# Attention of the expert layers: queries and keys written and fetched apart, from SyncE's queue; first steps in another order; exponentials one head at a time

## The chip, the cores and the metric

One NeuronCore of a Trainium2 chip runs the whole program, a chain of eight layers over 8 sequences of 512 tokens with 128 features, which stay in SBUF between layers. The metric is the device time of one execution in microseconds; the median of the runs counts. PE is TensorE, DVE VectorE, ACT ScalarE, POOL GpSimd, SP SyncE.

## What is computed

The change lies in the attention that stands ahead of the experts. It runs twice in a program (layers 6 and 8).

```
x = x + _L1_ffn_ref(_layernorm(x, axis=-1), wq, wk, wv, wo, ...)
...
h = x + _attention(_rmsnorm(x, g1), wq, wk, wv, wo)
y = h + _moe(_rmsnorm(h, g2), w_router, wg, wu, wd)
...
q = q * cos + _rotate_half(q) * sin        # 16 heads of 8 features
k = k * cos + _rotate_half(k) * sin
scores = jnp.einsum('bhqd,bhkd->bhqk', q, k) * scale
scores = jnp.where(causal, -jnp.inf, scores)
attn = jax.nn.softmax(scores, axis=-1)
out = jnp.einsum('bhqk,bhkd->bhqd', attn, v)
```

## The kernel before

`attention_stage` writes out every engine's program by hand: there is no scheduler, each engine takes its instructions in the order written, and semaphores order the engines against each other. The 16 heads are 8 pairs (p, or t in the loops over pairs), 4 quads of two pairs, and 2 halves of 64 partitions (e) in which the two heads of a pair stand.

Queries and keys are exact to more than bf16: `split` (POOL) cuts each into three bf16 parts, `write_parts` (SP) writes six combinations of parts for each half to `scratch` in DRAM, and `load_stacks` (ACT's queue) fetches them back as `stack`, in which each pair of heads has 48 rows in each half, queries (i = 0) beside keys (i = 1). One short bf16 product over 48 rows then gives the exact score.

A sequence s goes through these steps:
- `normed_row` (POOL), `turn_rows` (PE transposes), `take_turned` (ACT), `project` (PE, four products: queries, rotated queries, keys, rotated keys), `turn_products` (DVE, times cosine and sine), `split`, `write_parts`, `load_stacks`.
- `query_rows` (PE) gives the scores by query, `row_max` (DVE, L1331) their largest; `split_max`, `turn_max`, `take_max` and `send_max` bring the maxima of a quad into two further rows of `stack`, by four small DMAs.
- `key_rows` (PE, L1693) gives the scores by key with the maximum subtracted, into the two PSUM banks of `p_score`, one for each head; `weigh` (ACT, L1522) takes the exponential of both banks in one instruction; `mask` (POOL, L1442) clears what lies in the future; `sums` (PE, L1718) multiplies with the values.

Each pair has three units u of 512, 512 and 256 columns a head. `query_rows` runs four pairs ahead of `key_rows`: at pairs 0 to 3 of s it works on pairs 4 to 7 of s, at pairs 4 to 7 on pairs 0 to 3 of s+1. So the stack of s+1 must be there at the head of pair 4 of s, where PE waits on `stack_ready`. The parts of s+1 are finished by POOL at units (0, 0) to (0, 2) of s, SP writes both halves after `send_max(s, 1)`, and ACT waits for all twelve writes at (1, 2), between two exponentials, to issue the fetch. At the start of a stage POOL also clears `stack`'s rows of ones and `vals` (L1400 to L1403), PE waits for all four counts of `set_up`, and sequence 1's transposes and products come after the first four pairs of `query_rows`.

```
act.wait_ge(score_done, unit(s, p, u))
nc.scalar.activation(weights[:, p % SLOTS, :, FLAT[u]:FLAT[u] + USED[u]], p_score[:, :, 0:USED[u]],
                     ACT.Exp, scale=SCALE).then_inc(weight_ready, 1)
```

## Time and profile before

| | us |
|---|---|
| median of 3 runs (lowest to highest) | 3486.18 (3483.22 to 3491.31) |
| profiled execution, its own time | 3484.32 |
| its span | 3482.5 |
| PE busy | 2637.7 (76%) |
| DVE busy | 2211.2 (63%) |
| ACT busy | 1517.6 (44%) |
| POOL busy | 737.8 (21%) |

Times are positions in the span. A busy share is an average over eight layers with different limits, so it says little on this change; the stage windows and the waits of one stage are read instead. "Idle before" names what ended an engine's idle time, as inferred from semaphores.

### The profile page before, as it was taken

How to read it: one execution, taken by the hardware profiler on the slowest of the kernel's cores; microseconds unless marked ns; L12 is line 12 of the kernel's file. 1: busy time of each engine (PE TensorE's matmuls, PEld its weight loads, DVE VectorE, ACT ScalarE, POOL GpSimd, SP SyncE). 2: the span in 40 equal slices, each digit the busy share in tenths (PEclk: the TensorE clock that was granted, in tenths of full speed). 3: DMA queues.
4: the chain of work that ended last, by engine and by line, in shares of the span. 5: the costliest groups of instructions: out<-in, count | busy, mean ns of one | idle time of the engine just before them, and what ended most of it. 6: DMA issues, size and time to landing. Idle time of an engine off the chain costs nothing. (4 is left out here: it accounts for less than half of the span.)

```text
span 3482.5 us, 57709 instructions
## 1 busy us (share of the span) xinstructions
PE 2637.7 (76%) x19328; PEld 1539.0 (44%) x19328; DVE 2211.2 (63%) x6876; ACT 1517.6 (44%) x2337; POOL 737.8 (21%) x1110
## 2 busy tenths in 40 slices
PE   5886977774979999944777769946777277776896
PEld 2333645553634444421222347835666122222785
DVE  4345856667866676645766746667777467665664
ACT  2433533332545555531544546633343045445564
POOL 0000000000000000004555445320000255453643
PEclk9897999997999999975887869967776578887898
DMA  2000000000000000043233103310000142330233
GB/s 96 0 0 0 0 1 0 0 0 1 0 1 1 0 0 0 0 148 73 51 61 74 38 23 101 88 29 0 0 0 0 37 74 51 61 74 2 83 94 86
DMA packets 110657, 117.38 MB, mean 34 GB/s; under 512 B 14352, under 2 KB 102416, under 8 KB 108304
## 3 DMA queue, kind: packets, MB, share of 16 engines
q1 hardware_dynamic: 100240, 73.18, 7.7%
q10 hardware_dynamic: 2048, 25.17, 4.6%
q0 software_dynamic: 8192, 16.79, 1.7%
q8 instruction: 97, 1.59, 0.2%
q14 instruction: 80, 0.66, 0.1%
HBM read 60.82 MB, written 53.74 MB: 33 GB/s over the span
## 5 line engine op out<-in xcount | busy, mean ns | idle before, releaser
L1331 DVE CUSTOM_DVE_ANT_0 bank<-bank,late 128x512 f32<-128x512 f32 (+3 forms) x1024 | 473.4, 521 | 253.5 <-PE bank L1652 251.3
L1522 ACT ACTIVATE attn_weights<-bank 128x1024 f32<-128x1024 f32 (+1 forms) x384 | 338.8, 882 | 328.3 <-PE bank L1693 252.9
L1409 POOL TENSOR_SCALAR attn_xr<-x,attn_outer_mean_var,attn_outer_rstd 128x128 f32<-128x128 f32 x64 | 50.8, 797 | 1542.8 <-DVE attn_outer_rstd L294 1542.8
L1442 POOL TENSOR_SCALAR_AFFINE_SELECT attn_weights<-attn_weights 128x256 f32<-128x256 f32 x512 | 203.2, 410 | 377.4 <-ACT attn_weights L1522 373.2
L1693 PE MATMUL bank<-attn_stack 50*128 50x512 bf16 (+3 forms) x1024 | 154.4, 340 | 139.7 <-ACT attn_weights L1522 139.0
L1718 PE MATMUL bank<-attn_weights,attn_vals 128*32 128x512 f32 (+3 forms) x2048 | 238.8, 572 | 7.0 <-POOL attn_weights L1442 3.9
L1652 PE MATMUL bank<-attn_stack 48*128 48x512 bf16 (+3 forms) x1024 | 156.8, 348 | 109.1 <-DMA attn_stack<-attn_scratch 94.2
L1101 ACT ACTIVATE taylor_weights<-bank,consts 128x1024 f32<-128x1024 f32 (+1 forms) x192 | 176.3, 969 | 111.7 <-PE bank L1161 111.7
L1038 DVE SCALAR_TENSOR_TENSOR taylor_weights<-taylor_weights,early 128x1024 f32<-128x1024 f32 (+1 forms) x192 | 191.7, 1039 | 6.3 <-ACT taylor_weights L1101 2.5
L1051 DVE RECIPROCAL taylor_den<-taylor_den 128x512 f32<-128x512 f32 x32 | 107.3, 3353 | 124.7 <-ACT taylor_den L1107 124.7
L2030 DVE TENSOR_TENSOR moe_prod<-bank,moe_gate 128x384 f32<-128x384 f32 x184 | 102.5, 557 | 128.2 <-ACT moe_gate L2133 125.1
L2095 POOL DMA_INDIRECT moe_picked<-slot_rows_out,moe_slot x128 | 122.6, 958 | 170.8 <-DMA slot_rows_out<-moe_result 131.0
L2223 PE MATMUL bank<-late,moe_prodT 128*128 x1104 | 154.2, 275 | 2.6 <-ACT moe_prodT L2137 2.6
L1652 PEld LDWEIGHTS bank<-attn_stack 48*128 48x128 bf16 x1024 | 45.5, 99 | 239.2 <-DMA attn_stack<-attn_scratch 98.9
L1169 PE MATMUL bank<-taylor_weights,taylor_vals 128*32 128x512 f32 (+3 forms) x2048 | 151.1, 435 | 0.0
L1331 DVE DVE_READ_ACCUMULATOR2_ANT attn_biggest<- 128x1 f32 x1024 | 143.9, 141 | 0.0
L2223 PEld LDWEIGHTS bank<-late,moe_prodT 128*128 128x128 f32 x1104 | 137.9, 191 | 8.5 <-issue 4.5
L2086 POOL DMA_INDIRECT slot_rows_in<-moe_hr,moe_slot x128 | 124.8, 975 | 59.8 <-issue 43.9
L1693 PEld LDWEIGHTS bank<-attn_stack 50*128 50x128 bf16 x1024 | 46.0, 100 | 201.1 <-ACT attn_weights L1522 162.6
L2137 ACT COPY moe_prodT<-bank 128x384 f32<-128x384 f32 x184 | 88.1, 479 | 101.5 <-PE bank L2232 99.2
L2199 PE MATMUL bank<-expert_parts,moe_parts 128*128 x368 | 121.9, 331 | 1.8 <-ACT moe_parts L2127 1.1
L2200 PE MATMUL bank<-expert_parts,moe_parts 128*128 x368 | 121.3, 330 | 0.0
(442 smaller groups left out, 6011.8 us busy)
## 6 DMA issues: line engine op xcount, KB each, us to landing
attn_stack<-attn_scratch ACTq DMA_DIRECT2D x32, 768.0 KB
attn_scratch<-attn_parts SPq DMA_DIRECT2D x64, 192.0 KB
moe_xin<-slot_rows_in SPq DMA_DIRECT2D x184, 64.0 KB
slot_rows_out<-moe_result SPq DMA_DIRECT2D x184, 64.0 KB
attn_scratch<-attn_parts SPq DMA_DIRECT2D x64, 128.0 KB
attn_scratch<-attn_parts SPq DMA_DIRECT2D x64, 64.0 KB
attn_stack<-attn_max_rows SPq DMA_DIRECT2D x256, 2.0 KB
slot_rows_in<-zero SPq DMA_DIRECT2D x2, 1984.0 KB, 20.1
```

The costliest lines, as they stand in the source:

```text
L1038: nc.vector.scalar_tensor_tensor(part(n, side, b), part(n, side, b), 0.5, causal(b), ALU.add, ALU.mult).then_inc(weight_ready, 1)
L1101: nc.scalar.activation(part(n, side, b), k.psum[:, 2 * side:2 * side + 2, 0:USED[b]], ACT.Square, bias=k.const(4.0 / 32.0 ** 0.5), scale=C ...
L1169: last = mm(bank[32 * g:32 * g + 32, j * P:512], stationary(j, n * GROUP + g), weights[:, n % 2, g, FLAT[b] + c:FLAT[b] + c + 512 - j * P] ...
L1331: last = nc.vector.tensor_tensor_reduce(rows[:, e, c:c + n], rows[:, e, c:c + n], w("attn_future")[:, 512 - n:512], -1.0, 3e38, ALU.add, A ...
L1442: last = nc.gpsimd.affine_select(own, own, [[0, 2], [1, P]], ALU.is_ge, 0.0, base=0, channel_multiplier=-1)
L1522: nc.scalar.activation(weights[:, p % SLOTS, :, FLAT[u]:FLAT[u] + USED[u]], p_score[:, :, 0:USED[u]], ACT.Exp, scale=SCALE).then_inc(weigh ...
L1652: last = mm(rows[:, e, c:c + (i + 1) * P], stack[own, b, p, 0, i * P:(i + 1) * P], stack[own, b, p, 1, 0:(i + 1) * P], start=True, stop=True)
L1693: last = mm(p_score[:, e, c:c + 512 - j * P], stack[own, b, p, 1, j * P:(j + 1) * P], stack[own, b, p, 0, j * P:512], start=True, stop=True)
L1718: last = mm(p_sum[32 * c:32 * c + 32, j * P:512], vals[:, j * HEADS + h, (1 - e_of_rows) * VW:(3 - e_of_rows) * VW], weights[:, (2 * m + c ...
L2086: nc.gpsimd.indirect_dma_start(out=rows_in[part][:, :], out_offset=at, in_=hr[:, row, :], in_offset=None).then_inc(sent[part], 16)
L2095: nc.gpsimd.indirect_dma_start(out=picked[:, n, row % PLACES, :], out_offset=None, in_=rows_out[part][:, :], in_offset=at).then_inc(fetche ...
L2223: ins = mm(p_down[:, 0:P], prodT[:, i % 2, m * P:(m + 1) * P], w("moe_wd")[:, bass.ds(owners[i] + m * P, P)], start=(m == 0), stop=(m == H ...
```

## The change

- `stack` and `scratch` have queries and keys apart: `stack[:, s % 2, n, pair, :]`, n = 0 the queries, 1 the keys. A fetch moves one n: two DMAs, one for each half of the partitions.
- The fetches leave ACT's queue: `load_stack` on SP waits for `written[n]` and issues. SP's order in a sequence is now: maxima of quad 1, queries' fetch for s+1, keys' writes, keys' fetch, the other maxima, and at the end the queries' writes for s+2.
- POOL's `split` of the queries of s+2 is finished within s, at (7, 0); the keys' last three steps stay at (0, 0) to (0, 2) of s+1.
- First steps: DVE clears `stack` and `vals`, and splits sequence 0's keys; ACT writes them (`write_first_keys`); sequence 0's first two pairs are fetched ahead of the others; transposes and products of sequence 1 come ahead of the first `query_rows`; PE waits only for the identity.
- `weigh` takes one exponential for each head, `key_rows` runs head by head, and each head has its own count of `score_done` and `weight_ready`.

```diff
-        stack = sb("stack", [P, 2, PAIRS, 2, 512], BF16)
+        stack = sb("stack", [P, 2, 2, PAIRS, 512], BF16)
...
+                def clear():
+                    for n in range(2):
+                        nc.vector.memset(stack[:, n, 1, :, :].bitcast(F32), BOTH_ONES).then_inc(set_up, 1)
+                    nc.vector.memset(vals[:, :, :], 0.0).then_inc(vals_cleared, 1)
+                    dve.wait_ge(vals_cleared, 1)
+                    nc.vector.memset(vals[:, :, VW + D:VW + D + 1], 1.0).then_inc(set_up, 1)
+
+                def split_first_keys():
+                    dve.wait_ge(qk_read, 4)
+                    rest, own = qk[:, 1, :], parts[:, 1, :, :]
+                    step = Steps(dve, first_split, 0, 4)
+                    step(nc.vector.tensor_tensor(rest, rest, turned[:, 1, :], ALU.add))
+                    step(nc.vector.tensor_copy(own[:, 0, :], rest))
+                    step(nc.vector.tensor_tensor(rest, rest, own[:, 0, :], ALU.subtract))
+                    step(nc.vector.tensor_copy(own[:, 1, :], rest))
+                    nc.vector.tensor_tensor(own[:, 2, :], rest, own[:, 1, :], ALU.subtract).then_inc(part_ready[1], 1)
+                    step.end()
+
+                clear()
                 turn_products(0, 0, 0, 2)
                 turn_products(0, 1, 0, 2)
+                split_first_keys()
                 outer.statistics(dve, 1)
+                turn_products(1, 0, 0, 2)
+                turn_products(1, 1, 0, 2)
...
-                def load_stacks(s):
-                    for n in range(2):
-                        act.wait_ge(written[n], (s + 1) * PART_DMAS * 16)
+                def write_first_keys():
+                    act.wait_ge(part_ready[1], 1)
                     for e in range(2):
-                        nc.scalar.dma_start(stack[64 * e:64 * e + ROWS, s % 2, :, :, :].rearrange("p n i c -> p (n i c)"),
-                                            scratch[s % 2, e].rearrange("j (d n) i c -> (j d) (n i c)", n=PAIRS)).then_inc(stack_ready[s % 2], 16)
+                        own = parts[64 * e:64 * e + 64, 1, :, :]
+                        for slot, count in PLACES:
+                            nc.scalar.dma_start(scratch[0, 1, e, slot:slot + count, :, :].rearrange("j r c -> r j c"), own[:, 0:count, :]).then_inc(written[1], 16)
...
-                    act.wait_ge(score_done, unit(s, p, u))
-                    nc.scalar.activation(weights[:, p % SLOTS, :, FLAT[u]:FLAT[u] + USED[u]], p_score[:, :, 0:USED[u]],
-                                         ACT.Exp, scale=SCALE).then_inc(weight_ready, 1)
+                    for e in range(2):
+                        act.wait_ge(score_done, 2 * unit(s, p, u) - 1 + e)
+                        nc.scalar.activation(weights[:, p % SLOTS, e, FLAT[u]:FLAT[u] + USED[u]], p_score[:, e, 0:USED[u]],
+                                             ACT.Exp, scale=SCALE).then_inc(weight_ready, 1)
...
+                def load_stack(s, n, first, last, landed):
+                    sp.wait_ge(written[n], (s + 1) * PART_DMAS * 16)
+                    if s < 2:
+                        sp.wait_ge(set_up, 3)
+                    else:
+                        sp.wait_ge(score_done, 2 * unit(s - 2, PAIRS - 1, UNITS - 1))
+                    for e in range(2):
+                        sp.dma_start(stack[64 * e:64 * e + ROWS, s % 2, n, first:last, :].rearrange("p n c -> p (n c)"),
+                                     scratch[s % 2, n, e].rearrange("j (d n) c -> (j d) n c", n=PAIRS)[:, first:last, :].rearrange("p n c -> p (n c)")).then_inc(landed, 16)
...
                     send_max(s, 1)
                     if front(s + 1):
-                        for n in range(2):
-                            write_parts(s + 1, n)
+                        load_stack(s + 1, 0, 0, PAIRS, stack_ready[(s + 1) % 2])
+                        write_parts(s + 1, 1)
+                        load_stack(s + 1, 1, 0, PAIRS, stack_ready[(s + 1) % 2])
                     for m in range(2, QUADS):
                         send_max(s, m)
                     if s + 1 < SEQS:
                         send_max(s + 1, 0)
+                    if front(s + 2):
+                        write_parts(s + 2, 0)
...
-                    if n > 1:
-                        pe.wait_ge(weight_ready, n - 1)
-                    for j, c in BY_KEYS[u]:
-                        for e in range(2):
+                    for e in range(2):
+                        if n > 1:
+                            pe.wait_ge(weight_ready, 2 * (n - 1) - 1 + e)
+                        for j, c in BY_KEYS[u]:
```

On SP, in a sequence in the middle of a stage, the queue before reads as follows; the maxima of four quads are 16 small DMAs, and the three shapes of write come twice for the queries and twice for the keys.

```order
L1592 DMA attn_stack<-attn_max_rows 2x512 x16
L1584 DMA attn_scratch<-attn_parts 64x3x512
L1584 DMA attn_scratch<-attn_parts 64x2x512
L1584 DMA attn_scratch<-attn_parts 64x512
```

Now it reads, from the maxima of quad 1 on (the first three writes are the keys', the last three the queries' of the sequence after next, each coming twice):

```order
L1605 DMA attn_stack<-attn_max_rows 2x512 x4
L1614 DMA attn_stack<-attn_scratch 48x4096 x2
L1597 DMA attn_scratch<-attn_parts 64x3x512
L1597 DMA attn_scratch<-attn_parts 64x2x512
L1597 DMA attn_scratch<-attn_parts 64x512
L1614 DMA attn_stack<-attn_scratch 48x4096 x2
L1605 DMA attn_stack<-attn_max_rows 2x512 x12
```

The two fetches stand on either side of the keys' writes, and the maxima of quads 2 and 3 and of the next quad 0 stand behind the second fetch.

On DVE, at the start of a stage after the first statistics, before:

```order
L1323 TENSOR_TENSOR attn_qk<-bank,late 128x512
L1323 TENSOR_TENSOR attn_turned<-bank,late 128x512
L272 BN_STATS attn_outer_stats<-x 128x6 x28
L294 TENSOR_TENSOR attn_outer_rstd<-attn_outer_rstd 128x28
L1331 ISA bank,attn_biggest<-bank,late 128x512
```

and now (the pair of products comes twice before the split and twice after the statistics):

```order
L1364 MEMSET attn_stack 128x2048 x2
L1365 MEMSET attn_vals 128x3072
L1324 TENSOR_TENSOR attn_qk<-bank,late 128x512
L1324 TENSOR_TENSOR attn_turned<-bank,late 128x512
L1373 TENSOR_TENSOR attn_qk<-attn_qk,attn_turned 128x512
L1374 CAST attn_parts<-attn_qk 128x512
L1377 TENSOR_TENSOR attn_parts<-attn_qk,attn_parts 128x512
L272 BN_STATS attn_outer_stats<-x 128x6 x28
L294 TENSOR_TENSOR attn_outer_rstd<-attn_outer_rstd 128x28
L1324 TENSOR_TENSOR attn_qk<-bank,late 128x512
L1332 ISA bank,attn_biggest<-bank,late 128x512
```

The clears and the keys' split stand ahead of the second statistics, and sequence 1's products ahead of the first row maxima.

## Rows read from the trace of the kernel before

**Rows 1.** Stage windows; columns in the first line.

```profile
core 0: us, PE busy (x) PEld busy (x) DVE busy (x) ACT busy (x) POOL busy (x), PEclk, DMA share, GB/s
1555.00:2031.00 476.00, 324.82 (x2496) 120.97 (x2496) 301.07 (x1249) 211.83 (x273) 231.99 (x404) 0.77 0.30 58
2722.00:3201.00 479.00, 324.64 (x2493) 121.06 (x2494) 300.61 (x1248) 211.82 (x273) 232.03 (x404) 0.78 0.29 54
```

**Rows 2.** Waits of the first attention stage: total us, times, longest.

```profile
PE bank L1652 <- DMA attn_stack<-attn_scratch: 46.5, 8, 27.1
...
ACT attn_weights L1522 <- DMA attn_scratch<-attn_parts: 37.5, 7, 7.4
```

**Rows 3.** Timeline around sequence 1: start, us, engine, line, [idle before, releaser].

```profile
1679.40 1.02 ACT L1522 ACTIVATE attn_weights<-bank 128x1024 f32<-128x1024 f32 x1 [0.63 <-PE bank L1693]
...
1683.28 8.96 SPq L1584 DMA_DIRECT2D attn_scratch<-attn_parts  x12
...
1684.39 1.16 POOL L1433 TENSOR_TENSOR attn_parts<-attn_qk,attn_parts 128x512 bf16<-128x512 f32 x1
...
1694.13 0.78 ACTq L1505 DMA_DIRECT2D attn_stack<-attn_scratch  x2
1695.02 1.02 ACT L1522 ACTIVATE attn_weights<-bank 128x1024 f32<-128x1024 f32 x1 [6.31 <-DMA attn_scratch<-attn_parts]
...
1707.13 0.39 PE L1652 MATMUL bank<-attn_stack 48*128 48x512 bf16 x2 [2.54 <-DMA attn_stack<-attn_scratch]
...
1730.30 1.02 ACT L1522 ACTIVATE attn_weights<-bank 128x1024 f32<-128x1024 f32 x1 [0.63 <-PE bank L1693]
```

**Rows 4.** Windows: writes, fetch, and the work after it; columns as in rows 1.

```profile
1684.00:1694.10 10.10, 6.28 (x44) 1.98 (x40) 7.70 (x33) 3.62 (x5) 5.42 (x9) 0.66 0.68 156
1694.10:1707.10 13.00, 7.53 (x60) 3.36 (x60) 5.62 (x23) 6.33 (x8) 6.30 (x12) 0.74 0.79 122
1707.10:1730.30 23.20, 19.74 (x160) 6.89 (x164) 18.63 (x74) 12.86 (x17) 12.10 (x23) 0.93 0.01 3
```

**Rows 5.** The page's DMA issues: count, KB each.

```profile
attn_stack<-attn_scratch ACTq DMA_DIRECT2D x32, 768.0 KB
```

**Rows 6.** Timeline of the first steps of the first stage.

```profile
1560.81 3.14 POOL L1409 TENSOR_SCALAR attn_xr<-x,attn_outer_mean_var,attn_outer_rstd 128x128 f32<-128x128 f32 x4 [1100.40 <-DVE attn_outer_rstd L294]
1563.90 3.54 POOL L1400 MEMSET attn_stack<- 128x2048 f32 x2
1567.39 2.65 POOL L1401 MEMSET attn_vals<- 128x3072 f32 x1
...
1570.59 1.08 PE L239 MATMUL bank<-resident,attn_xr 128*128 128x128 f32 x4 [49.03 <-POOL attn_vals L1403]
...
1578.95 0.69 DVE L1323 TENSOR_TENSOR attn_turned<-bank,late 128x512 f32<-128x512 f32 x1 [0.19 <-PE bank L1634]
1579.56 5.50 DVE L272 BATCH_NORM_STATS2 attn_outer_stats<-x 128x6 f32<-128x128 f32 x28
...
1591.19 3.13 POOL L1409 TENSOR_SCALAR attn_xr<-x,attn_outer_mean_var,attn_outer_rstd 128x128 f32<-128x128 f32 x4 [3.92 <-DVE attn_outer_rstd L294]
...
1606.78 0.70 DVE L1331 CUSTOM_DVE_ANT_0 bank<-bank,late 128x512 f32<-128x512 f32 x1 [15.69 <-PE bank L1652]
...
1628.13 1.02 ACT L1522 ACTIVATE attn_weights<-bank 128x1024 f32<-128x1024 f32 x1 [6.33 <-PE bank L1693]
```

**Rows 7.** A clear on DVE in another layer: ns min/median/max.

```profile
L543 DVE MEMSET ffn_hz<- x2: 272/272/272, 311.4 to 843.0; 128x256 f32 x2
```

**Rows 8.** ACT's groups by shape, first stage: busy us, mean ns, idle before.

```profile
L1522 ACT ACTIVATE attn_weights<-bank 128x1024 f32<-128x1024 f32 x128 | 131.2, 1025 | 122.9 <-PE bank L1693 85.2 <-DMA attn_scratch<-attn_parts 37.5
L1522 ACT ACTIVATE attn_weights<-bank 128x512 f32<-128x512 f32 x64 | 38.2, 596 | 39.6 <-PE bank L1693 39.6
```

**Rows 9.** ACT's timeline in the last sequence, after its row maxima.

```profile
2008.65 1.03 ACT L1522 ACTIVATE attn_weights<-bank 128x1024 f32<-128x1024 f32 x1
...
2010.16 1.02 ACT L1522 ACTIVATE attn_weights<-bank 128x1024 f32<-128x1024 f32 x1 [0.49 <-PE bank L1693]
```

More of the change, by code:

```diff
@@ L1432, in split @@
                         if at == 4:
-                            nc.gpsimd.tensor_tensor(parts[:, n, 2, :], rest, parts[:, n, 1, :], ALU.subtract).then_inc(part_ready, 1)
+                            nc.gpsimd.tensor_tensor(parts[:, n, 2, :], rest, parts[:, n, 1, :], ALU.subtract).then_inc(part_ready[n], 1)
                             step.end()
-                steps = {(s, n): Steps(pool, pool_step[n], s, 4) for s in range(SEQS) for n in range(2)}
+                steps = {(s, n): Steps(pool, pool_step[n], s - n, 4) for s in range(SEQS) for n in range(2)}
                 def mask(s, p, u):
-                    pool.wait_ge(weight_ready, unit(s, p, u))
+                    pool.wait_ge(weight_ready, 2 * unit(s, p, u))
                     for j, c in BY_KEYS[u]:
@@ L1448, in _ @@
                         normed_row(s, t)
-                    if s == 0:
-                        clear()
-                    for n in range(2):
+                    for n in range(s + 1):
                         split(s, n, 0, 5)
@@ L1549, in _ @@
                                 take_max(s, 1)
-                            if at == (1, 2) and front(s + 1):
-                                load_stacks(s + 1)
                             if at == (0, 2):
@@ L1583, in write_parts @@
                                 rows = own[:, 0:count, :]
-                            sp.dma_start(scratch[s % 2, e, slot:slot + count, :, n, :].rearrange("j r c -> r j c"), rows).then_inc(written[n], 16)
+                            sp.dma_start(scratch[s % 2, n, e, slot:slot + count, :, :].rearrange("j r c -> r j c"), rows).then_inc(written[n], 16)
                 def send_max(s, m):
@@ L1591, in send_max @@
                             at = 4 * r + 2 * part
-                            sp.dma_start(stack[row:P:64, s % 2, 2 * m + r, 0, :], max_rows[at:at + 2, m % 2, :]).then_inc(max_sent[m % 2], 16)
+                            sp.dma_start(stack[row:P:64, s % 2, 0, 2 * m + r, :], max_rows[at:at + 2, m % 2, :]).then_inc(max_sent[m % 2], 16)
+                def load_stack(s, n, first, last, landed):
[7 more added lines that the diff above has]
+                                     scratch[s % 2, n, e].rearrange("j (d n) c -> (j d) n c", n=PAIRS)[:, first:last, :].rearrange("p n c -> p (n c)")).then_inc(landed, 16)
+                write_parts(0, 0)
                 for n in range(2):
-                    write_parts(0, n)
+                    load_stack(0, n, 0, FIRST_PAIRS, first_pairs)
+                for n in range(2):
+                    load_stack(0, n, FIRST_PAIRS, PAIRS, stack_ready[0])
+                write_parts(1, 0)
                 send_max(0, 0)
@@ L1599, in _ @@
                     if front(s + 1):
-                        for n in range(2):
-                            write_parts(s + 1, n)
+                        load_stack(s + 1, 0, 0, PAIRS, stack_ready[(s + 1) % 2])
+                        write_parts(s + 1, 1)
+                        load_stack(s + 1, 1, 0, PAIRS, stack_ready[(s + 1) % 2])
                     for m in range(2, QUADS):
@@ L1610, in _ @@
                 mm = nc.tensor.matmul
-                pe.wait_ge(set_up, 4)
+                pe.wait_ge(set_up, 1)
                 def turn_rows(s):
@@ L1615, in turn_rows @@
                     if s == 1:
[L1616 removed]
+                        pe.wait_ge(qk_read, 3)
                     if s > 1:
@@ L1651, in query_rows @@
                             own = slice(64 * e, 64 * e + ROWS)
-                            last = mm(rows[:, e, c:c + (i + 1) * P], stack[own, b, p, 0, i * P:(i + 1) * P], stack[own, b, p, 1, 0:(i + 1) * P],
+                            last = mm(rows[:, e, c:c + (i + 1) * P], stack[own, b, 0, p, i * P:(i + 1) * P], stack[own, b, 1, p, 0:(i + 1) * P],
                                       start=True, stop=True)
@@ L1750, in _ @@
                 project(0, 0, 4)
+                turn_rows(1)
+                project(1, 0, 4)
                 for p in range(4):
```

66 lines of the change are left out of this document (30 added, 36 removed).

## The prediction

> **What bounds the kernel now.** I read the stage windows first: the two attention stages last 476.0 and 479.0 us, 955 of 3482.5, no engine is busy throughout (PE 325, DVE 301, ACT 212, POOL 232 us in the first), and nothing outside them is touched [rows 1]. So the question is what each stage waits for. The waits of the first stage name it: PE waited 46.5 us for the fetch of `stack`, 27.1 of it once at the start, and ACT waited 37.5 us, seven times, for the writes to `scratch` [rows 2].
>
> One sequence in the timeline shows how these hang together. Let T be its first exponential, 1679.40. SP issues the twelve writes for the next sequence from 1683.28 in 8.96 us (0.75 each); POOL finished the keys' last part at 1685.55, T+6.15; ACT stands 6.31 us until the writes have landed, issues the fetch at 1694.13, and PE's row product at the head of pair 4 starts only at 1707.13, T+27.7, 13.0 us after the issue, having waited 2.54. The next sequence's T is 1730.30, 23.2 us after that, a period of 50.9 [rows 3]. The chain is therefore: parts ready, write, fetch, pair 4, and then work. Between issue and use the DMA engines were 0.79 busy, 10.3 of 13.0 us, leaving 2.7 for issue and landing; after pair 4 they are idle, and DVE is busy 18.6 of 23.2 us, so that last stretch is work and not waiting [rows 4]. The fetch is two transfers of 768 KB [rows 5].
>
> **The sum, part by part.** All against the profiled execution, 3484.32 us; the median of the runs is 3486.18, 1.86 above it.
>
> *Fetch in two halves, on SP.* Bytes are unchanged; their place is not. The queries' parts are now written at the end of the previous sequence, and their half is fetched from about T+5. What stays on the chain is the keys' half. Their parts are still ready at T+6.15, since POOL does the same last steps at the same units. Lower bound, nothing in front: six writes, 4.5 us of issue, and 1.9 from last issue to landing (1692.24 to 1694.13), T+12.6 [rows 3]. More likely the queries' fetch stands in front on the same engines: it starts near T+5.6, moves for 5.1 (half of 10.3), the keys' writes move for 3.4 more (half of the twelve writes' 6.9, which is 0.68 of 10.1 us [rows 4]), and 0.6 of landing gives T+14.7. Then the keys' fetch: 0.15 + 2.7 + 5.1. PE starts pair 4 at T+20.5 to T+22.7 instead of T+27.7. I take a gain of 4.5 rather than 5.0, because PE will have waited longer there: pairs 1 to 3 no longer lose ACT's 6.31, so PE is ready at T+27.7−6.31−2.54 = T+18.9 and stands about 4 us. The stretch before pair 4 shows what standing costs: a granted clock of 0.74 with such waits in it, 0.93 after [rows 4], so PE restarts at 1.2 GHz as it does today. Bounds: 7.2 if nothing is in front; 0 if a half costs 7.6 us of transfer instead of 5.1. Seven transitions in a stage: 31.5 us.
>
> The halves are 384 KB, and the first ones 96 KB. The Trainium skill (DMA: Bandwidth & Descriptors, section Bandwidth) speaks against cutting transfers up: it lists 6.15 us for 1 MB and 0.95 us for 64 KB, and recommends at least 1 MiB. Read as a fixed part, that is about 0.6 us a transfer by estimate, some 8 us less gain over fourteen transitions; the trace of before has no small fetch to show it.
>
> Behind SP's new waits stand the maxima: `send_max` of quads 2 and 3 now queues after the keys' fetch. Quad 2 is first used by pair 4's scores, right after the same fetch, so it costs nothing while it lands with it, and some tenths if later.
>
> *First steps.* POOL's rows are ready at 1563.95, but its clears (3.54 and 2.65 us) hold PE until 1570.59 [rows 6], because PE waits for all of `set_up`. On DVE these clears take 7.6 us at most (28 times the 256-column 272 ns [rows 7]) and end by 1568.3, when the first product would now be ready (DVE's first, four before the statistics, moves by 6.6). So 6.6 us earlier. The keys' split goes to DVE: five operations of at most 0.69 each (its product of that size [rows 6]), 3.45 us, set in front of the statistics, which move from 1579.56 to about 1576.5, 3.1 earlier [rows 6]. The queries' split runs beside it on POOL. Then comes the reordering: sequence 1's rows leave POOL at 1594.32 − 3.1 = 1591.2, its transposes and products take the 9.1 us that sequence 0's took (1570.59 to the statistics), and DVE's row maxima start at 1600.3 instead of 1606.8. The fetch must be there by then: the parts are ready at 1576.5, twelve writes on two queues and their transfer end near 1586, and even a whole fetch of 13.0 is in by 1599. The row maxima of four pairs then take 15 us, as before, and the first exponential follows directly, at 1615.5; before, sequence 1's products stood between, and it came at 1628.13 [rows 6]. Gain 12.5 us a stage; bounds 6.5 (the fetch is late) and 16.
>
> *Exponentials head by head.* A unit of 1024 columns costs ACT 1025 ns, one of 512 costs 596: two halves are 0.17 us more. The third unit's 256-column halves lie between 0.3 and 0.6, so 0 to 0.6 more; I take 0.17 there too, since the fixed part is the same. That is 384 × 0.17 = 65 us of ACT [rows 8]. Against it: between two units ACT now waits 0.49 us for PE [rows 9], and with head 0's bank free early PE fills it while ACT does head 1, which takes that wait away: 1.51 us from start to start becomes 1.19. This pays only where ACT and PE alternate alone, in the last sequence after its row maxima (twelve units, about 3 us) and a little elsewhere; in most pairs DVE sets the pace. On PE the second unit's four products, now head by head, lose half of their overlap, some 0.1 us. Net gain 4.5 us a stage, bounds −5 and 12.
>
> The Trainium skill (ScalarE: Activation LUTs, Rules for kernel authors) budgets about 0.3 us for each ACTIVATE plus 0.83 ns an element. By it the 384 more would cost 115 us of ACT, not 65; the rows disagree with that price, and the sum goes by the rows.
>
> Sum: 2 × (31.5 + 12.5 + 4.5) = 97 us. 3484.3 − 97 = 3387.3, and 3389 beside the median.
>
> **The rivals.**
> - *The fetch is hidden entirely* (the keys' half lands by T+18.9). For it: the DMA engines idle for 23 us of each period [rows 4]. Against it: even with nothing in front the chain gives T+20.5. Gain 8.8 a transition: 2 × (61.6 + 12.5 + 4.5) = 157, 3329 us.
> - *The chain keeps its length*: the queries' fetch pushes the keys' writes back by as much as the shorter fetch saves. For it: writes and fetches use the same engines. Only 2 × 17 = 34 us remain, 3452.
> - *ACT becomes the bound.* All 65 us end on the path and the handshake gains nothing: 3389 + 9 + 65 = 3463. Against it: ACT is busy 12.9 of 23.2 us after pair 4 [rows 4]. By the Trainium skill's price for ACTIVATE it would be 3513, slower than before.
> - *Slower: SP's one queue serializes.* If a half costs what the whole does now (10.3 us of transfer, a cost by rows of `stack` and not by bytes), the chain is T+5.6+10.3+3.4+0.6+0.15+2.7+10.3 = T+33.0, 5.3 later at each of fourteen transitions, +74, less the 34: 3526. It decides from a half of 8.9 us up; at 7.6 the transitions give nothing. For it: the trace shows no smaller fetch. Against it: the twelve writes, smaller pieces of the same bytes, need 6.9 us of the DMA engines and not more than the fetch's 10.3 [rows 4].
>
> **How the numbers follow.** Forecast 0.60, hidden 0.14, same length 0.14, ACT 0.07, SP 0.05. The range reaches from just under the first rival, 3325, to just over the second, 3455, and leaves out the last two. A measurement of this kernel can tell about 0.2%, 7 us, from no change. The first three cases are faster by more, and most of the fourth: 0.91. Within 0.2%: 0.03, slower: 0.06.
>
> **What would show it.** Right: ACT's waits for `attn_scratch` are gone; the keys' fetch is issued near T+15 and PE starts pair 4 near T+23 still waiting for it some 4 us; the period is 46 to 47 us; the first exponential comes 55 us after POOL's first row instead of 67.3; ACT is busy some 32 us more in each stage. Wrong: PE starts pair 4 with no wait for `attn_stack` (first rival), the keys' writes land at T+20 (second), ACT shows no idle time before exponentials (third), or a half's transfer takes over 7.6 us (fourth).

## The result, and the profile after

The changed kernel takes 3352.87 us (median of 4 runs, 3350.08 to 3354.80) against 3484.70 of the kernel before (4 runs beside it): a ratio of 0.9624, 95% interval 0.9598 to 0.9650. That is 132 us less where 97 were forecast. The profiled execution took 3350.08 us, with a span of 3348.3.

The stage windows come first (columns as in [rows 1]). Both stages now fit into 415 us, where they took 476 and 479. From POOL's first row to ACT's next table load they last 403.5 and 410.7 us (471.6 and 475.6 before), 133 us less, and the two spans differ by 134: the whole gain lies in the two stages.

```profile
1555.00:1970.00 415.00, 316.37 (x2500) 121.88 (x2500) 320.71 (x1289) 225.85 (x468) 222.84 (x399) 0.85 0.29 66
2655.00:3070.00 415.00, 317.47 (x2496) 122.15 (x2496) 314.78 (x1254) 224.07 (x464) 220.35 (x395) 0.84 0.28 62
```

The waits of the first stage, as in [rows 2] (total us, times, longest): ACT's waits for `attn_scratch` are gone, and PE waits five times for the fetch instead of eight, 3.2 us at most (in the second stage six times, 15.8 us in all).

```profile
ACT attn_weights L1535 <- PE bank L1725: 88.6, 101, 4.8
...
DVE bank L1332 <- PE bank L1684: 49.9, 70, 2.3
...
PE bank L1725 <- ACT attn_weights L1535: 20.9, 43, 0.9
...
PE bank L1684 <- DMA attn_stack<-attn_scratch: 10.9, 5, 3.2
```

The timeline around sequence 1, to be set beside [rows 3]. T is now 1659.67. POOL ends the keys' last part at 1667.05 (T+7.4), SP writes at once, issues the keys' fetch at T+13.7, and PE starts pair 4 at T+20.9 where it was T+27.7. The next T is 1701.75, a period of 42.1 instead of 50.9.

```profile
1659.67 1.09 ACT L1535 ACTIVATE attn_weights<-bank 128x512 f32<-128x512 f32 x2 [1.14 <-PE bank L1725]
...
1664.72 1.49 SPq L1614 DMA_DIRECT2D attn_stack<-attn_scratch  x2
...
1665.89 1.16 POOL L1447 TENSOR_TENSOR attn_parts<-attn_qk,attn_parts 128x512 bf16<-128x512 f32 x1
...
1667.08 3.95 SPq L1597 DMA_DIRECT2D attn_scratch<-attn_parts  x6
...
1673.41 0.78 SPq L1614 DMA_DIRECT2D attn_stack<-attn_scratch  x2
...
1680.54 0.39 PE L1684 MATMUL bank<-attn_stack 48*128 48x512 bf16 x2 [1.09 <-DMA attn_stack<-attn_scratch]
...
1701.75 1.08 ACT L1535 ACTIVATE attn_weights<-bank 128x512 f32<-128x512 f32 x2 [0.73 <-PE bank L1725]
```

The first steps, beside [rows 6]: PE's transposes wait for POOL's rows and for no clear; the keys' split on DVE ends at 1576.6; sequence 1's products keep DVE waiting 7.44 us; the first exponential comes 56.4 us after POOL's first row (67.3 before).

```profile
1559.59 3.14 POOL L1423 TENSOR_SCALAR attn_xr<-x,attn_outer_mean_var,attn_outer_rstd 128x128 f32<-128x128 f32 x4 [1100.41 <-DVE attn_outer_rstd L294]
...
1562.88 1.08 PE L239 MATMUL bank<-resident,attn_xr 128*128 128x128 f32 x4 [42.55 <-POOL attn_xr L1423]
...
1571.79 1.36 DVE L1373 TENSOR_TENSOR attn_qk<-attn_qk,attn_turned 128x512 f32<-128x512 f32 x1
...
1573.70 1.21 POOL L1447 TENSOR_TENSOR attn_parts<-attn_qk,attn_parts 128x512 bf16<-128x512 f32 x1
...
1573.93 1.52 DVE L1375 TENSOR_TENSOR attn_qk<-attn_qk,attn_parts 128x512 f32<-128x512 f32 x1
...
1575.95 0.69 DVE L1377 TENSOR_TENSOR attn_parts<-attn_qk,attn_parts 128x512 bf16<-128x512 f32 x1
...
1582.92 3.60 SPq L1614 DMA_DIRECT2D attn_stack<-attn_scratch  x8
...
1595.50 0.69 DVE L1324 TENSOR_TENSOR attn_qk<-bank,late 128x512 f32<-128x512 f32 x1 [7.44 <-PE bank L1664]
...
1599.66 0.69 DVE L1332 CUSTOM_DVE_ANT_0 bank<-bank,late 128x512 f32<-128x512 f32 x1
...
1615.96 1.09 ACT L1535 ACTIVATE attn_weights<-bank 128x512 f32<-128x512 f32 x2 [4.77 <-PE bank L1725]
```

ACT's exponentials by shape, beside [rows 8] (busy us, mean ns):

```profile
L1535 ACT ACTIVATE attn_weights<-bank 128x512 f32<-128x512 f32 x256 | 139.0, 596 | 59.9 <-PE bank L1725 59.5
L1535 ACT ACTIVATE attn_weights<-bank 128x256 f32<-128x256 f32 x128 | 44.0, 381 | 30.5 <-PE bank L1725 29.1
```

### The profile page after: what moved, and what is told of

It is laid out like the page before. It is cut to its first block and busy times, and to the rows that moved or that the text cites. A ratio compares the mean times of both kernels' runs of the same rounds, so it can differ in the third digit from the quotient of the medians.

```text
span 3348.3 us, 58153 instructions
## 1 busy us (share of the span) xinstructions
PE 2619.5 (78%) x19328; PEld 1539.6 (46%) x19328; DVE 2239.6 (67%) x6894; ACT 1543.2 (46%) x2721; POOL 714.4 (21%) x1092
## 5 line engine op out<-in xcount | busy, mean ns | idle before, releaser
L1535 ACT ACTIVATE attn_weights<-bank 128x512 f32<-128x512 f32 (+1 forms) x768 | 363.5, 524 | 187.8 <-PE bank L1725 184.3
L1423 POOL TENSOR_SCALAR attn_xr<-x,attn_outer_mean_var,attn_outer_rstd 128x128 f32<-128x128 f32 x64 | 50.9, 797 | 1561.3 <-DVE attn_outer_rstd L294 1561.3
L1725 PE MATMUL bank<-attn_stack 50*128 50x512 bf16 (+3 forms) x1024 | 185.5, 325 | 52.4 <-ACT attn_weights L1535 42.5
L1750 PE MATMUL bank<-attn_weights,attn_vals 128*32 128x512 f32 (+3 forms) x2048 | 211.1, 513 | 3.1 <-DVE attn_turned L1324 3.1
L2231 PE MATMUL bank<-expert_parts,moe_parts 128*128 x368 | 121.9, 331 | 2.2 <-ACT moe_parts L2159 1.7
L2232 PE MATMUL bank<-expert_parts,moe_parts 128*128 x368 | 121.2, 329 | 0.0
L2233 PE MATMUL bank<-expert_parts,moe_parts 128*128 x368 | 120.8, 328 | 0.0
```

What stands on the lines that cost most here:

```text
L1535: nc.scalar.activation(weights[:, p % SLOTS, e, FLAT[u]:FLAT[u] + USED[u]], p_score[:, e, 0:USED[u]], ACT.Exp, scale=SCALE).then_inc(weigh ...
L1725: last = mm(p_score[:, e, c:c + 512 - j * P], stack[own, b, 1, p, j * P:(j + 1) * P], stack[own, b, 0, p, j * P:512], start=True, stop=True)
L1750: last = mm(p_sum[32 * c:32 * c + 32, j * P:512], vals[:, j * HEADS + h, (1 - e_of_rows) * VW:(3 - e_of_rows) * VW], weights[:, (2 * m + c ...
L2231: mm(bank[:, 0:HIDDEN], parts[:, i % 4, 0, :], k.expert_parts[:, 0, bass.ds(at, HIDDEN)], start=True, stop=False)
L2232: mm(bank[:, 0:HIDDEN], parts[:, i % 4, 0, :], k.expert_parts[:, 1, bass.ds(at, HIDDEN)], start=False, stop=False)
L2233: return mm(bank[:, 0:HIDDEN], parts[:, i % 4, 1, :], k.expert_parts[:, 0, bass.ds(at, HIDDEN)], start=False, stop=True)
```

## The experiments

Two theories stood at the start. A: the 35 us beyond the forecast come from the transitions between sequences. B: they come from the heads. The table has every run; "first exp." is the time from POOL's first row to T of sequence 0, the periods are those from T to T, all in the first stage of the profiled execution. A ratio's interval is some ±0.002, 7 us, and that of a difference between two kernels some 10 us, so only larger differences are read. The second stage of the same profile can give a mean period that is 1 to 2 us different (43.7 in the changed kernel, 42.9 with half maxima), so tenths between these means say little.

| kernel | median us | ratio to before, 95% | first exp. | first period | mean of 7 periods |
|---|---|---|---|---|---|
| before | 3484.70 | | 67.3 | 51.3 | 50.6 |
| changed | 3352.87 | 0.9624 (0.9598 to 0.9650) | 56.4 | 43.7 | 42.6 |
| heads joined | 3355.85 | 0.9616 (0.9601 to 0.9631) | 56.1 | 41.5 | 43.0 |
| heads only | 3479.39 | 0.9973 (0.9963 to 0.9983) | 67.4 | 52.7 | 50.8 |
| fetches together | 3378.16 | 0.9689 (0.9675 to 0.9704) | 56.3 | 41.0 | 44.6 |
| old first steps | 3381.33 | 0.9700 (0.9685 to 0.9715) | 64.2 | 50.1 | 44.0 |
| keys' fetch on ACT | 3396.59 | 0.9728 (0.9709 to 0.9747) | 56.4 | 44.6 | 45.6 |
| all late, on SP | 3439.61 | 0.9848 (0.9829 to 0.9866) | 56.4 | 50.1 | 49.4 |
| keys' fetch in two parts | 3347.89 | 0.9593 (0.9575 to 0.9610) | 56.3 | 43.6 | 42.1 |
| early keys | 3350.23 | 0.9595 (0.9575 to 0.9615) | 56.8 | 40.6 | 43.2 |
| old order of sequence 1 | 3353.54 | 0.9619 (0.9596 to 0.9641) | 50.0 | 50.4 | 44.0 |
| clears on POOL | 3367.98 | 0.9660 (0.9637 to 0.9683) | 62.8 | 44.0 | 43.6 |
| two parts, half maxima | 3317.04 | 0.9518 (0.9495 to 0.9541) | 51.9 | 40.7 | 40.9 |
| two parts, sequence 1 between | 3333.16 | 0.9559 (0.9532 to 0.9586) | 50.4 | 40.2 | 42.0 |

### The heads, taken out and put in alone

```diff
-                    for e in range(2):
-                        act.wait_ge(score_done, 2 * unit(s, p, u) - 1 + e)
-                        nc.scalar.activation(weights[:, p % SLOTS, e, ...
+                    act.wait_ge(score_done, unit(s, p, u))
+                    nc.scalar.activation(weights[:, p % SLOTS, :, ...
```

> The changed kernel with one exponential for each unit again (both heads in one instruction, one count of score_done and weight_ready, products of a unit alternating between heads); fetches and first steps stay changed. Theory A (the 35 us beyond the forecast come from the transitions; the heads give the forecast's 4.5 us a stage): 5 to 12 us slower than the changed kernel, 3358 to 3365 us, and each period of the first stage 0.3 to 0.8 us longer than 42 to 43.7. Theory B (the heads give the surplus, in every pair, because PE no longer waits for a whole unit's exponential): 30 us slower or more, 3383 us and up, periods longer by 2 us or more. Theory C (ACT's additional instructions cost more than the handshake gives): faster than the changed kernel, below 3348.

The second run puts the opposite edit into the kernel before.

> The kernel before with nothing but the exponentials head by head. If the heads act alone (theory A), 0 to 10 us faster than before, 3475 to 3486 us: the chain over the fetch still sets each period of 51 us and takes back what PE saves ahead of pair 4, and only the last sequence and the stretch after pair 4 keep it. Theory B: 30 us faster or more, 3455 or less. Theory C: slower than before, 3490 or more.

Joined, the changed kernel cannot be told from itself (3 us slower by the medians, 3 faster by the ratios), so the 5 to 12 us of theory A are not seen there either; alone in the kernel before, the heads give 0.27% (0.17 to 0.37), about 9 us. Theory B falls: the surplus is in the transitions. So does C.

### The fetch: which part of the chain was worth what

```diff
-                        load_stack(s + 1, 0, 0, PAIRS, stack_ready[(s + 1) % 2])
                         write_parts(s + 1, 1)
+                        load_stack(s + 1, 0, 0, PAIRS, stack_ready[(s + 1) % 2])
                         load_stack(s + 1, 1, 0, PAIRS, stack_ready[(s + 1) % 2])
```

> The changed kernel with the queries' fetch issued behind the keys' writes, directly ahead of the keys' fetch, so that both halves land together; all else stays, SP's queue included. If the part of the fetch that stands behind the keys' writes sets the period (the forecast's chain): the keys' fetch is issued near T+14 and pair 4 starts 10 to 12 us later, near T+24.5 to T+26 instead of T+20.7, so 3.8 to 5.3 us at each of fourteen transitions, 53 to 75 us slower than the changed kernel, 3406 to 3428. If leaving ACT's queue was what counted and the fetch is hidden by DVE's work (rival): under 20 us slower, below 3373.

About 23 us slower, between the two. The timeline of this run in sequence 1 (T is 1656.16):

```profile
1663.02 3.92 SPq L1597 DMA_DIRECT2D attn_scratch<-attn_parts  x6
...
1667.04 2.56 SPq L1614 DMA_DIRECT2D attn_stack<-attn_scratch  x4
...
1678.60 0.61 PE L1684 MATMUL bank<-attn_stack 48*128 48x512 bf16 x2 [2.04 <-DMA attn_stack<-attn_scratch]
```

The expectation let the queries' fetch wait for the keys' writes to land. It doesn't: it goes out at 1667.04, as the last write is issued, and the whole takes 15.6 us from the keys' first write to pair 4, against 13.5 in the changed kernel. These 2.1 us cost 1.9 a period, so the chain still sets the pace when it gets longer. The run also prices what stands in front of the keys' writes: from their first write to their fetch it takes 5.9 us in the mean of sequences 1 to 6 (first stage), and 6.8 in the changed kernel, where the queries' fetch stands in front.

```diff
                         load_stack(s + 1, 0, 0, PAIRS, stack_ready[(s + 1) % 2])
                         write_parts(s + 1, 1)
-                        load_stack(s + 1, 1, 0, PAIRS, stack_ready[(s + 1) % 2])
...
+                            if at == (1, 2) and front(s + 1):
+                                act.wait_ge(written[1], (s + 2) * PART_DMAS * 16)
+                                for e in range(2):
+                                    nc.scalar.dma_start(stack[64 * e:64 * e + ROWS, (s + 1) % 2, 1, :, :] ...
```

> The changed kernel with only the keys' fetch given back to ACT's queue, which waits for the keys' writes between two exponentials at unit (1, 2), as it did before for both; queries' fetch, writes and first steps stay changed. If ACT's standing still was a cost of its own: ACT gets there near T+9 and stands until the keys have landed near T+13.7, so pairs 1 to 3 end some 4.5 us later, PE comes to pair 4 near T+23 with the fetch in, and the period grows by 2.3 to 4 us: 32 to 56 us slower than the changed kernel, 3385 to 3409. If the stall only fills time in which PE would wait at pair 4 anyway (rival): under 10 us slower, below 3363.

36 us by the ratio: ACT's standing still is a cost of its own. In sequence 1 of this run (T is 1660.63) ACT stands 4.08 us, and PE starts pair 4 at 1685.79, T+25.2, with no wait for the fetch at all.

```profile
1674.99 0.78 ACTq L1566 DMA_DIRECT2D attn_stack<-attn_scratch  x2
1675.88 1.08 ACT L1535 ACTIVATE attn_weights<-bank 128x512 f32<-128x512 f32 x2 [4.08 <-DMA attn_scratch<-attn_parts]
...
1685.79 0.38 PE L1688 MATMUL bank<-attn_stack 48*128 48x512 bf16 x2
```

```diff
-                        load_stack(s + 1, 0, 0, PAIRS, stack_ready[(s + 1) % 2])
-                        write_parts(s + 1, 1)
-                        load_stack(s + 1, 1, 0, PAIRS, stack_ready[(s + 1) % 2])
+                        for n in range(2):
+                            write_parts(s + 1, n)
+                        sp.wait_ge(written[1], (s + 2) * PART_DMAS * 16)
+                        for n in range(2):
+                            load_stack(s + 1, n, 0, PAIRS, stack_ready[(s + 1) % 2])
...
-                    if front(s + 2):
-                        write_parts(s + 2, 0)
```

> The changed kernel with writes and fetches of a sequence in the order of before, but from SP's queue: queries' and keys' writes behind the maxima of quad 1, a wait until all twelve have landed, then both fetches. Nothing waits on ACT. If the length of the chain is what counts: twelve writes land near T+15 to T+16, the whole fetch takes 11.5 to 13 more, pair 4 starts near T+27 to T+28, and the period is 48.5 to 50: 3437 to 3455 us, little better than the kernel before apart from its first steps. If leaving ACT's queue was the gain (rival): period at most 46, 3400 us or less.

As the chain's theory said: pair 4 starts at T+27.3 (T is 1668.16), and the period is 49.4. Leaving ACT's queue alone, with the chain as long as before, gives 1.2 us a period (1.6 in the second stage).

```profile
1673.10 8.90 SPq L1597 DMA_DIRECT2D attn_scratch<-attn_parts  x12
1683.82 1.70 SPq L1614 DMA_DIRECT2D attn_stack<-attn_scratch  x4
...
1695.49 0.61 PE L1683 MATMUL bank<-attn_stack 48*128 48x512 bf16 x2 [7.34 <-DMA attn_stack<-attn_scratch]
```

### What sets the pace once the fetch is in time

```diff
-                        load_stack(s + 1, 1, 0, PAIRS, stack_ready[(s + 1) % 2])
+                        load_stack(s + 1, 1, 0, FIRST_PAIRS, first_pairs[(s + 1) % 2])
+                        load_stack(s + 1, 1, FIRST_PAIRS, PAIRS, stack_ready[(s + 1) % 2])
```

> The changed kernel with the keys' fetch of every sequence cut in two, pairs 0 and 1 first (96 KB a half), the other six behind it; PE waits for the first part at pair 0 and for the rest at pair 2. If the fetch still ends the wait at pair 4 (PE waited 10.9 us there in the first stage, 1.1 to 3.2 at a time, and a lengthening of 2.1 us in the run with both fetches together cost 1.9 a period): that wait goes, pair 4 starts near T+18.5, 1.0 to 2.3 us a transition: 14 to 32 us faster than the changed kernel, 3321 to 3339. If DVE, busy 36 of 42.6 us, is what sets the period (rival): within 6 us of it, 3347 to 3359.

The second way to the same end finishes the keys' split a sequence earlier:

```diff
                                 if at == (6, 0):
-                                    split(s + 2, 0, 1, 2)
+                                    split(s + 2, 0, 1, 3)
...
                                 if at == (7, 1):
-                                    split(s + 2, 1, 0, 1)
...
+                                    split(s + 2, 1, 4, 5)
```

> The changed kernel with POOL's split done two steps to a unit, so that the keys' last part is ready at (7, 1) of the sequence before and not at (0, 2), and with the keys' writes sent behind the queries'; both fetches follow the maxima of quad 1 with nothing between them. The whole stack should be in near T+16.5, ahead of PE at T+18.5: PE's waits for the fetch go, 14 to 32 us faster than the changed kernel, 3321 to 3339. Rival (DVE sets the period): within 6 us, 3347 to 3359. Rival (POOL's masks come late behind two steps of split, and sums wait for them): slower than the changed kernel.

With two parts PE's waits for the fetch are gone from the first stage (with early keys 2.5 us are left), and yet the gain is 5 us by the medians or 11 by the ratios, within the intervals, where 14 to 32 were expected. In part the wait has only moved. SP sends quad 2's maxima behind the keys' fetch, and with two parts PE waits for them at pair 4's first scores by key: 7.9 us in the first stage and 15.1 in the second (0.5 and 0.9 in the changed kernel), where the waits for the fetch were 10.9 and 15.8. In sequence 2 (T is 1701.79) ACT has these maxima at 1715.66; SP begins to send them at 1717.98, after the four transfers of the keys' fetch (the fifth transfer of that row belongs to quad 3).

```profile
PE bank L1727 <- DMA attn_stack<-attn_max_rows: 7.9, 6, 3.2
...
1715.09 0.57 ACT L1530 CAST attn_max_rows<-bank 8x512 bf16<-8x512 f32 x1 [0.59 <-PE bank L1715]
...
1716.22 1.71 SPq L1615 DMA_DIRECT2D attn_stack<-attn_scratch  x4
1717.98 8.15 SPq L1606 DMA_DIRECT2D attn_stack<-attn_max_rows  x5
...
1723.43 0.39 PE L1727 MATMUL bank<-attn_stack 50*128 50x512 bf16 x2 [1.17 <-DMA attn_stack<-attn_max_rows]
```

With early keys the waits for maxima are 8.8 and 4.8 us: from sequence 1 on SP sends those of quad 1 behind twelve writes, from T+7.4 to T+8.5 on in the first stage. Such waits count in the transitions that have them. Over sequences 0 to 5 of both stages, in the changed kernel and in the one with two parts, a period in which PE waits 0.4 us or less for SP's transfers lasts 41.7 to 42.7 us, one with 2.1 us or more 43.5 to 44.4. No run sends quad 2's maxima ahead of the keys' fetch, so what their place costs is not taken apart. Whose work makes up the 42 us that are left, the next run asks (the maxima of half the columns are left out, so DVE has less to do):

```diff
-nc.vector.tensor_tensor_reduce(rows[:, e, c:c + n], rows[:, e, c:c + n], w("attn_future")[:, 512 - n:512], ...
+nc.vector.tensor_tensor_reduce(rows[:, e, c:c + n // 2], rows[:, e, c:c + n // 2], w("attn_future")[:, 512 - n:512 - n // 2], ...
```

> The kernel with the keys' fetch in two parts, and DVE's row maxima taken over the first half of each block's columns only (the maxima of the other half are left out of the computation), so that DVE has some 12 us less work in each sequence; PE, ACT, POOL and the DMAs do the same as in that kernel. If DVE sets the period of 42.1 us once the fetch is in time: periods of 38 or less, 56 us faster or more, 3292 us or below. If PE and ACT between them set it (PE is busy 36.5 of 42, and its products wait for exponentials): periods of 40.6 or more, at most 21 us faster, 3326 or above.

Windows over the steady part, columns as in [rows 1]; first two parts, then the same with half maxima:

```profile
1660.00:1900.00 240.00, 208.30 (x1785) 81.74 (x1783) 205.92 (x821) 157.97 (x326) 155.47 (x281) 0.92 0.36 81
```

```profile
1660.00:1900.00 240.00, 213.15 (x1806) 83.26 (x1807) 152.07 (x848) 161.16 (x333) 153.78 (x283) 0.92 0.33 76
```

DVE falls from 206 to 152 us of 240, a quarter less, and the period only from 42.1 to 40.9 (in the second stage from 42.8 to 42.9), while PE rises to 213. So DVE does not set the pace. That PE does, with its handshakes, fits the transitions without waits, but is not shown for the others: PE waits 9.9 and 18.6 us for maxima in this run. The time, 26 us less by the ratios, lies beyond the 21 of that theory, at least in part because the first row maxima also got shorter (first exponential at 51.9, 4.4 earlier in each stage), which the expectation had left out.

### The first steps

DVE's part of the edit:

```diff
-                clear()
                 turn_products(0, 0, 0, 2)
                 turn_products(0, 1, 0, 2)
-                split_first_keys()
                 outer.statistics(dve, 1)
-                turn_products(1, 0, 0, 2)
-                turn_products(1, 1, 0, 2)
```

> The changed kernel with the first steps of the kernel before: POOL clears and splits both, PE waits for all clears, SP writes both and fetches the whole stack, sequence 1's products behind the first row maxima. If the 10.9 us by which the first exponential came earlier go through to the end of the stage: 22 us slower than the changed kernel, 3372 to 3378. If the first transition takes them back (the keys of sequence 1 wait for something else): under 8 us slower, below 3361. If more than the first exponential moved (the second period too): 28 or more.

27 us by the ratio, close to the third case: 7.8 a stage in the first exponential (not 10.9) and 6.4 in the first period (5.7 in the second stage). Two parts of it, undone singly. First the order (PE's part; the same move on DVE and ACT, and on SP the maxima of quad 0 go ahead of sequence 1's queries' writes):

```diff
-                turn_rows(1)
-                project(1, 0, 4)
                 for p in range(4):
                     for u in range(UNITS):
                         query_rows(0, p, u)
                     if p == 2:
                         turn_max(0, 0)
+                turn_rows(1)
+                project(1, 0, 4)
```

> The changed kernel with only the order of sequence 1 undone: its transposes and products stand behind the row maxima of sequence 0's first four pairs again, on PE, DVE and ACT; DVE's clears and split, the first fetch in two parts and all else stay. Theory (the order matters for the first transition, not for the first exponential): the first exponential keeps its place within 2 us, 56 us after POOL's first row, but sequence 1's parts come late, its keys' fetch is issued some 20 us after the first exponential and not 13, and the first period is 49 to 51 us instead of 43.7: 4 to 8 us a stage, 8 to 17 us slower than the changed kernel, 3361 to 3370. The forecast's reading (the order brings the first exponential forward by some 3 us, and nothing else): first exponential 59 us after the row, first period unchanged, 6 us slower.

Neither reading holds. The first exponential comes 6.4 us earlier without the reordering, and the first period is 6.7 longer: the keys' fetch goes out 19.9 us after it instead of 13.1. In the second stage the first exponential comes 6.5 us earlier and the first period is 3.8 longer. Over the whole program nothing is left of either (3353.54 us against 3352.87): the reordering only moves the time.

```profile
1609.89 1.08 ACT L1535 ACTIVATE attn_weights<-bank 128x512 f32<-128x512 f32 x2 [6.45 <-PE bank L1725]
...
1629.78 0.78 SPq L1614 DMA_DIRECT2D attn_stack<-attn_scratch  x2
...
1636.63 0.60 PE L1684 MATMUL bank<-attn_stack 48*128 48x512 bf16 x2 [6.59 <-DMA attn_stack<-attn_scratch]
```

```diff
+                    if s == 0:
+                        clear()
                     for n in range(s + 1):
                         split(s, n, 0, 5)
...
-                pe.wait_ge(set_up, 1)
+                pe.wait_ge(set_up, 4)
```

> The changed kernel with only the clears back on POOL, behind its first rows, and PE waiting for all four of them. By the forecast's step (PE's transposes held from 1563.95 to 1570.59 by the clears) everything up to the first exponential moves by 5.5 to 6.6 us, 62 to 63 us after POOL's first row instead of 56.4: 11 to 13 us slower than the changed kernel, 3364 to 3366. Rival (DVE is busy enough there, with 7 us of clears of its own that it now gets rid of, that half or more is hidden): under 6 us slower.

First exponential 6.4 us later, 13 us by the ratio: the forecast's step on the clears holds. The rest of the first steps, about 14 us if the parts add up (the keys' split on DVE, writes on two queues, a first fetch in parts), was not taken apart.

A last kernel combines what was learned: the fetch in two parts, and sequence 1's products in the middle of the row maxima, where DVE had waited 7.44 us.

```diff
-                turn_rows(1)
-                project(1, 0, 4)
                 for p in range(4):
                     for u in range(UNITS):
                         query_rows(0, p, u)
+                    if p == 1:
+                        turn_rows(1)
+                        project(1, 0, 4)
```

> The kernel with the keys' fetch in two parts, and in the first steps sequence 1's transposes and products set between the row maxima of pairs 1 and 2 (in the changed kernel they stand ahead of pair 0, before it stood behind pair 3); the maxima of quad 0 are sent ahead of sequence 1's queries' writes. In the changed kernel DVE waits 7.44 us for sequence 1's products, at 1588 to 1595.5, while sequence 0's first two pairs already lie in the stack. If that gap can be filled without delaying sequence 1: first exponential 49 to 52 us after POOL's first row (56.4), first period 43 to 45 as in the changed kernel: 8 to 14 us faster than the kernel with the fetch in two parts, 3334 to 3340. If sequence 1's parts come later by as much as the first exponential comes earlier, as in the run with the old order (rival): no change, 3345 to 3351.

3333.16 us, ratio 0.9559 (0.9532 to 0.9586): clear of the changed kernel. DVE's row maxima begin at 1587.84 and its wait for the products shrinks to 1.76 us; the first exponential is at 50.4 and the first period is not longer but 40.2 (43.6 in the second stage). Against the kernel with two parts alone, 12 us by the ratios, it is at the edge of what can be told.

```profile
1587.84 0.70 DVE L1334 CUSTOM_DVE_ANT_0 bank<-bank,late 128x512 f32<-128x512 f32 x1
...
1597.36 0.69 DVE L1326 TENSOR_TENSOR attn_qk<-bank,late 128x512 f32<-128x512 f32 x1 [1.76 <-PE bank L1667]
...
1609.72 1.09 ACT L1538 ACTIVATE attn_weights<-bank 128x512 f32<-128x512 f32 x2 [5.03 <-PE bank L1728]
```

## Why the prediction was right, and where its sum was off

The direction, the mechanism and the range held. By the two profiles, over both stages: up to the first exponential 22 us (forecast 25), the fourteen periods 107.5 (forecast 63), after the last T 3.4. The heads, forecast at 9 wherever they fall, lie in the last two.

- **The transition, 4.5 us forecast, 7.7 measured.** This is the term that was mis-sized, in several of its parts. In the first stage the keys' parts are ready at T+6.8 to T+7.4, not T+6.15: I had read one sequence, and in the kernel before they lie between T+6.1 and T+8.6. The queries' fetch, which I let put off the keys' fetch by 2.1 us, puts it off by about 0.9. So it goes out at T+13.1 to T+14.7, mean 13.8, not T+15; in the five transitions where PE waits it is used 6.5 to 7.1 us later, not 7.95; and pair 4 starts at T+20.6 in the mean (T+21.3 in the second stage), the early end of T+20.5 to T+22.7, and I had shaded it to T+23. That this meets the bound with nothing in front (T+20.5) is luck in part: parts that come 0.9 us later and writes that take 0.4 more are made up for by a fetch that takes 1.1 less. Then 1.0 us more comes after pair 4 (22.3 to the next T in the mean of sequences 0 to 5, 23.3 before; 0.5 in the second stage), which I had as unchanged.
- **PE stands about 4 us at pair 4**: it stands 0 to 3.2. The shading for it was not borne out as a whole, as the clock below shows.
- **First steps, 12.5 forecast, 11.0 at the first exponential.** The clears are right to 0.2 us (6.4 against 6.6). The statistics start at 1576.56, as said, but that is luck: in this profile POOL's first row comes 1.2 us earlier than before, so they moved by 1.8 us and not by 3.1, as the keys' split took 4.85 us and not 3.45. The step that failed is the order: it was credited with bringing the first exponential forward, and it holds it back, to pay in the first period.
- **The heads, 4.5 a stage forecast:** nothing measurable in the changed kernel. ACT is busy 26 us more in the whole program, not 65, since the second of a pair starts before the first has ended (a pair of 512 columns takes 1.09 us, two apart would take 1.19). The Trainium skill's price (ScalarE: Activation LUTs, Rules for kernel authors), 115 us by estimate, is further off still; the page gives it for an ACTIVATE whose bias is a pointer operand, and these exponentials have `bank` as their only input. That DVE sets the pace in most pairs, as I wrote, did not hold either, as the run with half maxima shows.
- **The rivals.** The time lies nearer to the first, the fetch hidden entirely (3329), than to the forecast (3387). Its state is not reached: PE waits for the fetch in eleven of fourteen transitions. Its price, 8.8 us a transition or a period of 41.8, is about what the transitions without waits show (41.7 to 42.7). The run with two parts, which takes the waits for the fetch away, comes only to 3348; in part this is because the maxima behind the fetch then come late. The second, a chain of the same length, is the run with all late, 3440. For the third and fourth nothing was seen: ACT still idles 90.4 us before its exponentials in the first stage, and a half is used 6.8 us after its issue.
- **The cut into smaller transfers.** The Trainium skill (DMA: Bandwidth & Descriptors, section Bandwidth) spoke for 8 us less gain by my estimate. No run shows such a loss: with the keys' fetch cut again, into 96 and 288 KB, the kernel was not slower.

## What to carry to other kernels

Follow the chain from the last write to the first use, and move whatever is ready early out of it: the queries' writes and the fetch that did not have to wait for the keys' (4.8 us a period, all late against fetches together), the queries' fetch (1.9), the wait on an engine that others need (3.0). Price a transfer in front of the critical one from both ends; here it cost about 0.9 us, where I had put 2.1. And before pricing the wait's complete removal, ask what stands behind the transfer in the same queue, and what the engines need without the wait: here the maxima came late in the fetch's place, and a transition without waits still lasted some 42 us.

## What was not expected of the hardware

**The clock takes back part of a wait.** Windows of the changed kernel, each sequence cut at pair 4 (columns as in [rows 1]): in sequence 2, then in sequence 3.

```profile
1701.75:1722.31 20.56, 15.76 (x157) 6.93 (x150) 18.36 (x74) 14.03 (x29) 16.52 (x29) 1.00 0.71 155
...
1745.40:1766.07 20.67, 18.88 (x157) 7.67 (x154) 16.50 (x66) 13.33 (x27) 14.69 (x27) 0.79 0.70 154
```

```profile
1722.31:1745.40 23.09, 20.82 (x160) 7.19 (x164) 18.59 (x73) 13.58 (x28) 11.89 (x22) 0.89 0.01 2
1766.07:1787.57 21.50, 18.79 (x164) 6.82 (x164) 19.68 (x79) 14.20 (x30) 12.91 (x25) 1.00 0.01 2
```

In sequence 2 PE ran at the full clock (1.00, 2.4 GHz) up to pair 4, then stood 2.15 us, and the work after it went at 0.89, partly at 1.2 GHz, and took 23.1 us. In sequence 3 it was slower first (0.79), was not early, did not stand, and did the rest at 1.00 in 21.5. Up to pair 4 both took 20.6: in sequence 2 because the fetch was not there sooner, in sequence 3 because PE was not. Sequence 4 went like sequence 2 (1.00, then 0.93), sequences 1 and 5 like sequence 3 (0.86 and 0.83, then 1.00; sequence 1 stood 1.09 us). In the second stage the work after pair 4 went at 1.00 in the one sequence without a wait, and at 0.84 to 0.93 behind waits of 2.2 to 3.0 us; the kernel before had only 0.82 to 0.93 there, always behind a wait of 1.4 us or more. This is where the 1.0 us after pair 4 comes from, as far as rows show; no run changed the clock alone. The Trainium skill (TensorE: Matmul & The Clock Gate, section HAM oscillation — how this bites in real kernels) describes a kernel in which a wait for a transfer lets the clock fall and the next tile starts slow; these rows agree.

**DVE and POOL slow each other.** The keys' split on DVE took 1.36 and 1.52 us for two operations while POOL split the queries, and 0.69 for the last one, when POOL had ended; POOL's cast took 0.95 beside it and 0.61 alone. The Trainium skill (SBUF — State Buffer, section SBUF: two separate sides) names a port pair that the two engines lock against each other; the trace agrees. In four runs (both stages of the changed kernel, clears on POOL, old order, sequence 1 between) the first of these operations took 0.89 to 1.50 us, each time 0.06 us more than POOL worked beside it. The split's 4.85 us instead of 3.45 hold up the statistics by 1.4 us.
